# Banded attention and a gated feed-forward on one core: eight transposes of the attention weights alternate with the projection matmuls

**Trace summary.** How to read it: one execution, slowest core, us unless ns; L and a number is a source line. 1 busy time by engine, 2 the same in 40 slices (tenths; PEclk the granted TensorE clock), 3 DMA queues, 4 the chain that set the end, 5 groups by cost and what they waited for, 6 DMA issues and landing times. The chain is left out here.

```text
span 1013.1 us, 26324 instructions
## 1 busy us (share of the span) xinstructions
PE 961.2 (95%) x8445; PEld 850.5 (84%) x8445; DVE 781.6 (77%) x3038; ACT 617.9 (61%) x1915; POOL 418.1 (41%) x788
## 2 busy tenths in 40 slices
PE   5899999998999899989998999899999996999996
PEld 3588989897989898979898989798889985888895
DVE  5776787877797779777977797779687877787885
ACT  4265666756575667565766675657666667555553
POOL 3432353434353435343534353434343533244434
PEclk9999999999999999999999999999999998999998
DMA  9000000000000000000000000000000011000101
GB/s 329 25 2 4 4 3 2 3 2 5 2 3 2 5 2 4 1 5 1 4 2 5 2 3 2 5 2 3 3 4 2 2 57 39 11 31 21 41 21 42
DMA packets 15380, 17.71 MB, mean 17 GB/s; under 512 B 2892, under 2 KB 14181, under 8 KB 15256
## 3 DMA queue, kind: packets, MB, share of 16 engines
q1 hardware_dynamic: 14552, 13.88, 4.2%
q10 hardware_dynamic: 704, 2.17, 0.6%
HBM read 11.74 MB, written 4.19 MB: 16 GB/s over the span
## 5 line engine op out<-in xcount | busy, mean ns | idle before, releaser
L1224 POOL TENSOR_SCALAR s<-s,neg_em,inv 128x256 f32<-128x256 f32 x512 | 277.0, 556 | 0.1
L867 ACT ACTIVATE s<-s,neg_m 128x256 f32<-128x256 f32 x512 | 253.0, 502 | 0.0
L1221 POOL TENSOR_TENSOR r<-em,inv 128x12 f32<-128x12 f32 x128 | 26.7, 209 | 427.7 <-DVE inv L1055 427.7
L1038 DVE CUSTOM_DVE_ANT_0 s<-ps_s,masks 128x256 f32<-128x256 f32 x512 | 186.7, 421 | 0.1
L858 ACT ACTIVATE q_hi<-ps_proj,bias_col 128x256 fp32r<-128x256 f32 x129 | 61.2, 474 | 184.8 <-PE ps_proj L575 184.8
L670 PE MATMUL ps_row<-pt,v 128*64 128x128 f32 (+1 forms) x1536 | 139.4, 317 | 1.0 <-DVE ot_lo L1117 1.0
L1114 DVE COPY pt<-ps_row 128x512 f32<-128x512 f32 x128 | 87.6, 684 | 64.4 <-PE ps_row L615 63.7
L670 PEld LDWEIGHTS ps_row<-pt,v 128*64 128x64 f32 x1536 | 90.1, 136 | 36.6 <-issue 1.1
L615 PE MATMUL ps_pt<-ident,s 128*128 128x128 f32 x512 | 85.9, 292 | 17.1 <-issue 16.8
L867 ACT ACTIVATION_READ_ACCUMULATOR s<-s,neg_m 128x1 f32 x512 | 99.5, 194 | 0.0
L997 DVE SCALAR_TENSOR_TENSOR q_lo<-ps_proj,bias_col,q_hi 128x256 fp32r<-128x256 f32 x129 | 61.4, 476 | 47.5 <-ACT key_hi L858 47.4
(11 more groups left out here) (264 smaller groups left out, 2611.4 us busy)
## 6 DMA issues: line engine op xcount, KB each, us to landing
x_res<-in_x SPq DMA_DIRECT2D x8, 512.0 KB, 10.4
out<-f_y SPq DMA_DIRECT2D x16, 256.0 KB, 2.1
raw_k<-in_wk ACTq DMA_DIRECT2D x1, 1024.0 KB, 7.9
raw_v<-in_wv SPq DMA_DIRECT2D x1, 1024.0 KB, 9.8
raw_q<-in_wq ACTq DMA_DIRECT2D x1, 1024.0 KB, 11.4
raw_o<-in_wo SPq DMA_DIRECT2D x1, 1024.0 KB, 10.6
f_int_gate<-in_w_gate SPq DMA_DIRECT2D x1, 768.0 KB, 4.9
f_int_up<-in_w_up SPq DMA_DIRECT2D x1, 768.0 KB, 6.7
```

The costliest lines, as they stand in the source:

```text
L867: last = nc.scalar.activation(s[:, slot, u, :], s[:, slot, u, :], ACT.Exp, bias=neg_m[:, slot, u:u + 1], accum_out=total[:, slot, u:u + 1])
L1038: nc.vector.tensor_tensor_reduce(out=s[:, slot, u, :], in0=ps_s[h][:, tile * WIN:(tile + 1) * WIN], in1=masks[:, MASK_AT[2 * st.cp + tile] ...
L1224: last = nc.gpsimd.tensor_scalar(s[:, slot, u, :], s[:, slot, u, :], neg_em[:, slot, u:u + 1], inv[:, slot, u:u + 1], ALU.add, ALU.mult)
```

**Timings so far.**

| | before |
|---|---|
| median of 3 runs | 1016.48 us |
| the profiled execution, time | 1014.9 us |
| the profiled execution, span | 1013.1 us |
| TensorE matmuls busy | 961.2 us (95%) |
| TensorE weight loads busy | 850.5 us (84%) |
| VectorE busy | 781.6 us (77%) |
| ScalarE busy | 617.9 us (61%) |
| GpSimd busy | 418.1 us (41%) |
| mean granted clock of TensorE | 0.979 of full speed |

**Task.**

```python
x = x + _layernorm(_L0_attn_ref(_layernorm(x, axis=-1), ...), axis=-1)      # x: 2 x 2048 x 256, float32
x = x + _layernorm(_L0_ffn_ref(_layernorm(x, axis=-1), ...), axis=-1)

# attention: 16 heads of 64, a band of 129 keys; outside the band the score is 0, not minus infinity
Q, K, V = x @ Wq + bq, x @ Wk + bk, x @ Wv + bv
scores = jnp.einsum('bhid,bhjd->bhij', Q, K)
band = jnp.abs(diff) <= 64
columns = jnp.where(band[None, None], scores, jnp.float32(0.0))
attn = jax.nn.softmax(columns, axis=-1)
out = (attn @ V) @ Wo + bo

# feed-forward: silu(x @ w_gate.T) * (x @ w_up.T) @ w_down.T, integer weights over 127, 768 hidden
```

**Modification.** The eight transposes are no longer issued as one block ahead of the projection. Each is followed by one of the first eight matmuls of the projection of queries and keys, and the last four matmuls follow the eighth pair. The signal that a bank of transposes is full still stands on its fourth transpose. The waits of the projection (its bank of PSUM taken away, and the turned tokens in the last pair of a chunk) now come ahead of the transposes. It acts in every full step that has transposes.

```diff
+            def wait_projection(st):
+
+                wait_evacuated(pe, st.c, first_item(st.p) - 2)
+                if st.p == PAIRS - 1:
+                    pe.wait_ge(xnt_lo, xnt_count(st.c + 1))
+
+            def project_part(st, part):
+
+                dst, name, cols = ((item_bank(first_item(st.p))[:, 0:CHUNK], "q", slice(0, CHUNK)),
+                                   (item_bank(first_item(st.p))[:, CHUNK:2 * CHUNK], "k", slice(HALF, XW)))[part // 6]
+                a, b = THREE[part % 6 // KE]
+                k, p = part % KE, (st.p + 1) % PAIRS
+                xp = st.cp if st.p < PAIRS - 1 else 1 - st.cp
+                return nc.tensor.matmul(dst, w[name, a][:, k, p * P:(p + 1) * P], xnt[b][:, xp, k, cols],
+                                        start=(part % 6 == 0), stop=(part % 6 == 5))
+
...
-            def transpose_weights(st):
+            def transpose_weights(st, queries_keys=None):
+
 
                 pe.wait_ge(weights_done, st.k + 1)
                 for h in range(2):
...
                         last = nc.tensor.transpose(ps_pt[h][:, n * P:(n + 1) * P],
                                                    s[:, st.pos % SLOTS, 2 * tile + h, at:at + P], ident[:, :])
-                    last.then_inc(pt_mm, 1)
+                        if n == 3:
+                            last.then_inc(pt_mm, 1)
+                        if queries_keys is not None:
+                            project_part(queries_keys, 4 * h + n)
+                if queries_keys is not None:
+                    for part in range(8, 4 * len(THREE)):
+                        last = project_part(queries_keys, part)
+                    last.then_inc(proj_mm, 1)
...
-                if reached(behind.k, 0) and (full or kk < LAG):
+                if full and reached(behind.k, 0):
+                    wait_projection(st)
+                    transpose_weights(behind, st)
+                elif reached(behind.k, 0) and kk < LAG:
                     transpose_weights(behind)
-                if full:
+                elif full:
                     projections(st, True)
-                else:
+                if not full:
                     last_output_projection(kk)
```

**Outcome.** Change in run time: +0.48%.

The changed kernel takes 1021.27 us (median of 20 runs, 1018.44 to 1024.68), the kernel before 1016.44 us (20 runs, 1014.79 to 1019.73). The ratio is 1.0048, with a 95% interval from 1.0037 to 1.0059: half a per cent slower, 4.8 us.

A forecast was written before the change was run, and what follows sets the result against it. The prediction took TensorE to bound the kernel, busy for 961.2 of 1013.1 us. Transposes and matmuls keep their prices in either order and the later banks lie off the path, so the sum is zero: 1015.5 us, between 1002 and 1032.

The forecast's parts named there:

- within 0.2%: The case that the whole kernel's time stays within 0.2% of before, given a chance of 0.41.
- the price of a pair: In the alternating block, a transpose and a projection matmul cost 0.107 + 0.12 = 0.227 us, as before.
- A real price of 0.08 us for every matmul behind a transpose: Rival: changing operation costs 0.08 us; 7 more in 125 steps are 70 us, 1086 us; chance of slower 0.27.
- A transpose cheapened to 0.067 us by a neighbour: Rival: matmuls hide transposes' weight loads, 0.067 instead of 0.107 us; 40 us saved, 976 us; chance of over 0.2% faster 0.32.
- the later hand-off: The two banks of transposes finish 0.36 and 0.84 us later; VectorE takes the second late enough that this costs nothing.
- 8 pairs and 4 matmuls 2.30 us either way. The sum is zero.: In each step's block of 8 transposes and 12 matmuls, both orders take 2.30 us, so nothing is gained or lost.
- the first recorded start behind it: The first projection matmul is recorded 0.03 us after the last transpose, 0.08 too early, so the 0.32 us is no cost.

**Why the prediction was wrong.**

The prediction forecast no change, 1015.5 us within 1002 to 1032. The time of 1021.27 us lies in the range, which is 30 us wide, but it moved by 4.8 us, more than the uncertainty, where "within 0.2%" had been the likeliest case.

**Nearly right: the price of a pair.** The prediction gave a transpose 0.107 us and a projection matmul 0.12 us, next to each other or apart, 0.227 for a pair. Measured in one step of the changed kernel: 0.232 us a pair. Both rivals fell with it. A real price of 0.08 us for every matmul behind a transpose would have made each step 0.56 us longer; most steps became 0.00 to 0.02 us longer. A transpose cheapened to 0.067 us by a neighbour would have made them 0.32 us shorter. The Trainium skill, TensorE: Matmul & The Clock Gate, section LDWEIGHTS (loading the stationary operand), has a load take its number of columns over 1.2 in ns. By that rule a transpose and a projection matmul, with 128 columns to load each, could not take less than 0.213 us as a pair in any order (an estimate from the page's figure). The trace has 0.107 us for a transpose, which agrees, and 0.232 us for the pair, which lies above it. It does not show that the load is what binds: in the kernel before, two transposes with only 66 columns to load and the two matmuls behind them took 0.46 us, and without 0.24 for the matmuls that leaves 0.11 for each transpose.

**Right: the later hand-off is off the path.** The second bank of transposes was to be 0.84 us later and VectorE not to care, as read from one step. In that kind of step VectorE's copy still starts directly behind its own preceding instruction, 0.87 us behind the start of the last transpose. Over all 128 steps it does care: its idle time ahead of this copy grew from 64.4 to 88.7 us. That costs nothing, since the weights times the values begin at least 0.48 us behind the end of both copies in both kernels, and TensorE waits for nobody but at the jumps back (and once for 0.2 us), there for 17.8 us in the changed kernel and 16.8 and 17.7 us in two traces of the kernel before.

**Wrong: "8 pairs and 4 matmuls 2.30 us either way. The sum is zero."** The sum took the block in which the instructions changed places as equally long in both orders, to a precision that its rows of 0.01 us did not have, and took all else of TensorE's stream as untouched. Neither held. The main cause of the measured loss is the new order itself: TensorE waits for no hand-off more than before, but works more slowly at full clock, by 1.8 us, inside that block and in the output projection.

- At full clock the attention was 1.81 us longer in one trace of the changed kernel and 1.96 us in a second, with the first step of six turns left out; a second trace of the kernel before differs by 0.12 us there. The block of eight transposes and twelve matmuls took 2.366 us in place of 2.353 on average: 0.013 us in each of 119 steps, 1.59 us. The output projection took 0.78 us more: in the thirteenth step of all eight turns its first tile of 25 matmuls takes 2.93 us instead of 2.84. The scores and the projection of the values gave 0.57 us back. With alternation in all steps but the first of each turn the kernel took 1018.59 us beside 1016.72, and 1.70 us stood in the trace, in the same two places. With the alternation in that first step alone it took 1017.17 us, within the noise, and the 1.70 us were gone. With only the waits moved it took 1016.86 beside 1016.43 us, and they were gone too.
- The rest of the loss, 1.3 to 3 us, is not shown to come from one place. At the jump back of the loop the granted clock falls to 0.50. In both traces of the changed kernel one of six such stretches lasted 6.83 us instead of 3.41, in neither trace of the kernel before did any, though one of these had such a stretch ahead of the attention's first step; that costs 1.36 us in the changed kernel's first trace. Over all executions the mean granted clock was 0.97675 (20 runs) and 0.97740 (10 runs) with the change and 0.97852 before (50 runs), and the difference is 1.8 and 1.1 us of 1018; a further 12 runs of the kernel before gave 0.97792, which by the same sum is 0.6 us for no change at all. The traces suggest how a small loss could grow: in the first trace of the kernel before, a turn of 99.04 us keeps step with clock falls 98.99 us apart; in the changed kernel one of 99.69 us does not, and drifts until TensorE restarts 0.97 us behind the fall. That this drift causes the long stretch was not tested, and it speaks against it as the change's cost that the kernel before drifted in its second trace (99.26 us a turn), and that a kernel with alternation in the first step of each turn alone had a long stretch and did not measurably lose.

The first steps are 2.38 us longer than in the first trace of before as a mean of the changed kernel's two, and 0.63 as a mean of before's two: 1.75 us. With the difference of the means outside them, 1.83 us, that is 3.6 us, between the 3.1 and 4.8 us that the two sets of runs show. Only the 1.83 us are shown to be the change's: the kernel with the waits alone moved, which did not measurably lose, has its first steps 1.44 us longer too.

What stays open is why the block takes 0.013 us more in the new order, and why the first tile of the output projection has two paces. The pace of the tile is no wait, the other engines stand at the same distance from it in both kernels (VectorE's normalisation begins 0.31 and 0.29 us ahead of it, GpSimd's scaling 1.37 and 1.38 us behind it), and slow tiles occur in the kernel before as well, in 5 of 15 chunks against 13, but there only in the fifth steps of a turn and never in the thirteenth, where all eight more of the changed kernel are. With the transposes in two late blocks instead of alternating it occurred in 10 of 15, with the waits alone moved the thirteenth step stayed fast at 10.831 us. The two late blocks also made the block of transposes and projection longer, by 3.28 us in all. So both terms go with the order or the lateness of the transposes, not with the alternation as such.

**What to carry to other kernels.**

Mixing two kinds of instruction on TensorE gains only if the trace shows that one leaves a gap which the other can fill; read it from the distance between starts on both sides of a border, not from the first recorded start behind it, which here was 0.08 us early. When one engine is busy for 95% of the span, "as before" needs more precision than one step's rows give: 0.013 us in each of 119 steps was 1.59 us here. A change of order can also shift the pace of a block whose own text is untouched, so the whole turn is to be compared, step by step. And the first steps behind a loop's jump back differ by over 1 us between two executions of one kernel: take the steps outside them for the mechanism, and many runs for the rest.

**What was not expected of the hardware.**

- The same 25 matmuls of 256 columns run at one of two paces, 2.84 to 2.85 or 2.93 us, and keep the pace for the whole tile, while the second tile takes 2.85 to 2.86 in either case.
- The half-clock stretches behind a jump back came in two lengths, 3.41 and 6.83 us, although the idle times ahead of them (2.6 to 3.3 us) did not sort them; behind one idle time of 3.09 us there came none.
- Two matmuls of 256 columns take 0.34 us directly behind the weights times the values and 0.23 us elsewhere, and the kernel that opens its steps with the projection instead of transposes had nearly every step 0.02 to 0.03 us longer. That the one explains the other is not shown.
